# A graph layer's node stage: two of ScalarE's and one of VectorE's steps change their place in the round

## The diff under test

On ScalarE the squares of the residual go between the two gates, the squares of the state to the end of the round (now of block t-1, not t-2), and the normalisation is that of block t-4, whose shift was computed in the round before. The copy of the next block's first half goes to the front. On VectorE `add_mean`, the sum that the tanh reads, moves from behind `update` to the end of the round. `resid` gets four buffers, the store follows a round later, and the pipeline has one round more at its end.

```diff
-        resid = sb("resid", [P, 2, ROWS, D], F32)
+        resid = sb("resid", [P, 4, ROWS, D], F32)
...
-            turns(engine, step, 4, blocks - 4, blocks + 3, UNROLL)
+            turns(engine, step, 6, blocks - 4, blocks + 4, UNROLL)
...
-                if live(peeled, 3):
-                    store(t.at(-3), last_parts if peeled == blocks + 2 else P)
+                if live(peeled, 4):
+                    store(t.at(-4), last_parts if peeled == blocks + 3 else P)
...
+                if live(peeled, -1):
+                    high_x(t.at(1), 0)
                 if live(peeled, 1):
                     tanh(t.at(-1))
                 if live(peeled, 0):
                     gates(t, 0)
-                if live(peeled, -1):
-                    high_x(t.at(1), 0)
-                if peeled == 2:
-                    act.wait_ge(spread_clear, 1)
-                if peeled is None or peeled >= 3:
-                    act.wait_ge(var_set, t.n - 2)
-                if live(peeled, 2):
-                    square_state(t.at(-2))
+                if live(peeled, 3):
+                    square_result(t.at(-3))
                 if live(peeled, 0):
                     gates(t, 1)
                 if live(peeled, -1):
                     high_x(t.at(1), 1)
-                if live(peeled, 3):
-                    square_result(t.at(-3))
-                    normalise(t.at(-3))
+                if live(peeled, 4):
+                    normalise(t.at(-4))
+                if peeled == 1:
+                    act.wait_ge(spread_clear, 1)
+                if live(peeled, 1):
+                    if peeled is None or peeled >= 2:
+                        act.wait_ge(var_set, t.n - 1)
+                    square_state(t.at(-1))
...
-                if not t.below(2):
-                    dve.wait_ge(result_set, t.n - 1)
+                if not t.below(4):
+                    dve.wait_ge(result_set, t.n - 3)
...
                 if live(peeled, 1):
                     update(t.at(-1))
-                if live(peeled, 0):
-                    add_mean(t)
-                if peeled is None or peeled >= 2:
+                if peeled is None or 2 <= peeled < blocks + 3:
                     dve.wait_ge(rstd_set, t.n - 1)
                 if live(peeled, 3):
                     turn_shift(t.at(-3))
                 if live(peeled, 2):
                     residual(t.at(-2))
+                if live(peeled, 0):
+                    add_mean(t)
```

More of the change, by code:

```diff
@@ L1100, in square_result @@
                 act.wait_ge(less2_set, t.n + 1)
-                squares_of(1, resid[:, t.slot], less2[:, t.slot], spread[:, t.at(3).slot, 1]).then_inc(squared2_set, 1)
+                squares_of(1, resid[:, t.slot4], less2[:, t.slot], spread[:, t.at(3).slot, 1]).then_inc(squared2_set, 1)
             def normalise(t):
@@ L1107, in normalise @@
                 for j in range(ROWS):
-                    ins = act.activation(result[:, t.slot, j], resid[:, t.slot, j], ACT.Identity,
+                    ins = act.activation(result[:, t.slot, j], resid[:, t.slot4, j], ACT.Identity,
                                          bias=shift[:, t.slot, j:j + 1], scale=rstd[:, t.at(3).slot, 1, j:j + 1])
@@ L1230, in scale @@
                 dve.wait_ge(less1_set, t.n + 1)
-                if not t.below(2):
-                    dve.wait_ge(result_set, t.n - 1)
+                if not t.below(4):
+                    dve.wait_ge(result_set, t.n - 3)
                 for j in range(ROWS):
-                    ins = dve.scalar_tensor_tensor(out=resid[:, t.slot, j], in0=new[:, t.slot, j],
+                    ins = dve.scalar_tensor_tensor(out=resid[:, t.slot4, j], in0=new[:, t.slot, j],
                                                    scalar=less1[:, t.slot, j:j + 1], in1=gamma_ps,
@@ L1242, in residual @@
                 for j in range(ROWS):
-                    ins = dve.scalar_tensor_tensor(out=resid[:, t.slot, j], in0=resid[:, t.slot, j],
+                    ins = dve.scalar_tensor_tensor(out=resid[:, t.slot4, j], in0=resid[:, t.slot4, j],
                                                    scalar=rstd[:, t.slot, 0, j:j + 1], in1=x_beta[:, t.slot, j],
```

## The computation

```python
h = jnp.concatenate([x[row], x[col]], axis=-1)
msgs = jax.nn.silu(h @ W1.T + b1) @ W2.T + b2
agg = jax.ops.segment_sum(msgs, row, num_segments=n_nodes)
agg = agg / (cnt + 1e-08)
gi = agg @ w_ih.T + b_ih
gh = x @ w_hh.T + b_hh
i_r, i_z, i_n = jnp.split(gi, 3, axis=-1)
h_r, h_z, h_n = jnp.split(gh, 3, axis=-1)
r = jax.nn.sigmoid(i_r + h_r)
z = jax.nn.sigmoid(i_z + h_z)
n = jnp.tanh(i_n + r * h_n)
x_new = (1.0 - z) * n + z * x
...
y = gamma * (x_new - mu) / jnp.sqrt(var + 1e-05) + beta
x = _layernorm(x + y, axis=-1)
```

## Where the time went without the edit

| engine | busy, whole span | share | busy, 2000 to 2100 us |
|---|---|---|---|
| TensorE, matmul | 2222.1 us | 82% | 81.27 us |
| TensorE, weight load | 1910.9 us | 70% | 69.91 us |
| VectorE | 2028.8 us | 74% | 89.88 us |
| ScalarE | 1414.7 us | 52% | 73.50 us |
| GpSimd | 1406.2 us | 52% | 45.85 us |

### Its profile

The page is one execution under the profiler, slowest core; times in us unless marked ns, Lnnn a source line. Parts: engine busy times, 40 slices in busy tenths (PEclk is TensorE's granted clock), DMA queues, the critical chain, the costliest instruction groups (busy, mean ns, idle before and its releaser), DMA issues.

```text
span 2725.3 us, 48214 instructions
## 1 busy us (share of the span) xinstructions
PE 2222.1 (82%) x13972; PEld 1910.9 (70%) x13972; DVE 2028.8 (74%) x5181; ACT 1414.7 (52%) x3399; POOL 1406.2 (52%) x950
## 2 busy tenths in 40 slices
PE   4567689999999999986487888878887878788873
PEld 2244478999899998976476776667676667666763
DVE  5977755566566656653288888888888888888896
ACT  1144433333333333331157777777777777777776
POOL 1022245777777777775234444444444444444444
PEclk9999989999999999997799888988898989898886
DMA  8999997777777777776645555555555555555552
GB/s 330 393 393 395 395 392 195 139 141 143 137 138 144 141 136 140 143 132 112 125 170 193 193 191 191 192 192 192 192 192 192 192 192 192 192 192 192 192 193 72
DMA packets 144901, 542.93 MB, mean 199 GB/s; under 512 B 16612, under 2 KB 18918, under 8 KB 132366
## 3 DMA queue, kind: packets, MB, share of 16 engines
q1 hardware_dynamic: 97826, 414.04, 40.1%
q0 software_dynamic: 47040, 128.49, 25.3%
HBM read 259.66 MB, written 282.80 MB: 199 GB/s over the span
## 4 chain that ended last, share of the span: by engine, by line
DVE 27%; issue 12%; ACT 10%; PE 1%; DVEq 1%; ACTq 0%; POOL 0%; DMA 0%; POOLq 0%
ACT squares L1091 7%; DVE resid L1243 6%; DVE rz L1204 5%; DVE new L1222 5%; DVE resid L1234 5%; DVE nxt_lo L1194 2%; ACT nxt_hi L1078 2%; DVE cand L1213 1%; DVE cand L1208 1%; DVE var_eps L1254 1%; DVE less L1227 1%; DVE shift L1258 1%; PE nrz_ps L1163 0%; PE h_ps L1164 0%; DVEq L1202 0%
## 5 line engine op out<-in xcount | busy, mean ns | idle before, releaser
L404 POOL DMA_INDIRECT xe<-in_x_dram,gidx x392 | 393.4, 1004 | 168.4 <-issue 144.6
L1050 POOL TENSOR_TENSOR new<-x_in,cand 128x1024 f32<-128x1024 f32 x98 | 232.6, 2373 | 429.4 <-ACT cand L1082 429.4
L416 POOL DMA_INDIRECT sums<-total,sidx x196 | 313.5, 1600 | 152.5 <-DMA sums<-total,sidx 58.1
L1147 PE MATMUL turn_ps<-ident,x_in 128*128 128x128 f32 x784 | 150.4, 324 | 274.7 <-DVE nxt_lo L1194 246.8
L1108 ACT ACTIVATE result<-resid,shift,rstd 128x256 f32<-128x256 f32 x392 | 203.9, 591 | 304.8 <-DVE shift L1258 304.8
L518 ACT ACTIVATE sig<-hid_ps 128x512 f32<-128x512 f32 x98 | 58.6, 598 | 548.3 <-PE hid_ps L680 548.3
L1163 PE MATMUL nrz_ps<-hh_hi,nxt_hi 128*128 128x512 f32 x784 | 332.1, 424 | 0.0
L1163 PE MATMUL nrz_ps<-hh_hi,nxt_lo 128*128 128x512 f32 x784 | 328.4, 419 | 0.0
L1163 PE MATMUL nrz_ps<-hh_lo,nxt_hi 128*128 128x512 f32 x784 | 326.2, 416 | 0.0
L1058 POOL TENSOR_TENSOR rstd<-var_eps,minus_half 128x8 f32<-128x8 f32 x99 | 172.5, 1742 | 291.0 <-DVE var_eps L1254 290.9
L1147 PEld LDWEIGHTS turn_ps<-ident,x_in 128*128 128x128 f32 x784 | 105.5, 164 | 309.3 <-DVE nxt_lo L1194 276.9
(11 more groups left out here) (177 smaller groups left out, 7071.6 us busy)
## 6 DMA issues: line engine op xcount, KB each, us to landing
sums<-fill SPq DMA_DIRECT2D x131, 1152.0 KB, 5.8
g_in<-sums SPq DMA_DIRECT2D x97, 1536.0 KB, 7.5
x_in<-in_x_dram SPq DMA_DIRECT2D x97, 512.0 KB, 3.6
out_dram<-result SPq DMA_DIRECT2D x97, 512.0 KB, 3.0
xe<-in_x_dram,gidx POOLq DMA_INDIRECT x392, 3.7
sums<-total,sidx POOLq DMA_INDIRECT x196, 6.0
g_in<-sums SPq DMA_DIRECT2D x1, 1008.0 KB
xe<-in_L_gnn_w_hh_dram SPq DMA_DIRECT2D x1, 768.0 KB, 5.7
```

The lines of the kernel that those rows point to most:

```text
L404: pool.indirect_dma_start(out=xe[:, t.slot4, j, :], out_offset=None, in_=x[:, :], in_offset=bass.IndirectOffsetOnAxis(ap=gidx[:, t.slot4, ...
L416: pool.indirect_dma_start(out=sums[:, :], in_=total[:, t.total_slot, tile, :], in_offset=None, out_offset=bass.IndirectOffsetOnAxis(ap=sid ...
L1050: pool.tensor_tensor(new[:, t.slot], x_in[:, t.slot4], cand[:, t.slot], ALU.subtract).then_inc(diff_set, 1)
L1147: ins = pe.transpose(turn_ps[:, k, jj * P:(jj + 1) * P], x_in[:, t.slot4, 2 * h + jj, k * P:(k + 1) * P], ident[:])
```

## A guess before measuring

VectorE was taken to set the node stage's pace. A net 0.95 us a round over 94 rounds gave 89 us, less 8 us for TensorE: 2648 us predicted, range 2630 to 2678.

## Timing with the edit

The kernel now needs 4.1% less time.

The kernel after takes 2616.81 us (median of four runs, 2610.66 to 2620.87) against 2728.39 us before: a ratio of 0.959, 95% interval 0.9568 to 0.9612, or 111.6 us less. The profiled execution took 2620.87 us, with a span of 2619.1 us.

What follows compares the result with a forecast made beforehand.

Steps and rivals of the forecast that it cites:

- The main cause: VectorE before the variances: waits 1.21 us a round, 114.2 us over 94 rounds, for ScalarE's squares; moving them removes it.
- The reason given beside it: ScalarE before the normalisation: idle 291.0 us awaiting a shift of the same round; taking the previous round's shift ends this.
- The wait that the late sum opens: VectorE before the shift: the moved sum no longer covers GpSimd's root, about 0.2 us new waiting, 0.3 at most.
- The net of both: Node stage: removed wait for squares less new wait at the shift, 0.95 us a round, 94 rounds, 89 us gained.
- TensorE's 8 us: TensorE in the node stage: clock dips and a 12.5 us round leave less to catch up in; 8 us off the gain.
- The other side: Node stage: TensorE's dips make every round wait for products, pace unchanged plus longer tail, 2735 us; slower given 0.04.

## Afterwards

### Why the prediction was right on the main move and too small in size

The kernel became 111.6 us faster (2728.39 to 2616.81 us, ratio 0.959). The forecast was 2648 us, at the earliest 2630. It failed at the price of the sum's new place: it counted only what that place costs, and left out the end of the round, where it gives back about 23 us. It also took off 8 us for TensorE that nothing took.

**The main cause, forecast and shown.** VectorE, the engine that sets the pace, waited 1.2 us in each of some 95 rounds for the squares of the residual. ScalarE computed them behind its second gate and a copy, as the forecast said, and that gate needs a sum that VectorE forms in the middle of the same round. In the kernel before, ScalarE's and then VectorE's rows of one round:

```profile
2007.77 1.07 ACT L1086 ACTIVATE rz<-rz 128x1024 f32<-128x1024 f32 x1 [0.39 <-DVE rz L1204]
...
2009.20 0.51 ACT L1091 ACTIVATE squares<-resid,less 128x256 f32<-128x256 f32 x1
...
2010.69 0.49 ACT L1091 ACTIVATE squares<-resid,less 128x256 f32<-128x256 f32 x1
```

```profile
2009.47 0.68 DVE L1194 TENSOR_TENSOR nxt_lo<-turn_ps,nxt_hi 128x512 fp32r<-128x512 f32 x1
2011.38 0.17 DVE L1254 TENSOR_SCALAR var_eps<-spread 128x8 f32<-128x8 f32 x1 [1.23 <-ACT squares L1091]
```

Moving these squares between the gates took the wait away: 114.2 us of idle time before the variances became 0.0. With the squares of the residual alone put back, the kernel ran at 1.0044 of the time before, the 1.21 us wait back in every round and the whole gain gone. With ScalarE's order alone, VectorE's left as before, it ran at 0.9519, faster than the whole change.

**The reason given beside it: not the cause.** The forecast tied the late squares to ScalarE's 291.0 us of idle time before the normalisation, which waited for a shift of the same round. With the squares alone put back, the normalisation waited for nothing and the squares were as late as ever. With the normalisation alone put back into the round of its shift, behind the state's squares, the variances waited for nothing. What the later normalisation does is another thing: without it the kernel ran at 0.9803, 58 us over the kernel after, because VectorE waited 0.44 us a round for a gate behind a late tanh. The whole gain needs both moves, and the squares' place carries the most.

**The wait that the late sum opens: right.** The forecast said that moving VectorE's sum for the tanh to the end of the round would uncover GpSimd's root for 0.2 us a round, 0.3 at most. The new wait is 0.28 us (26.3 us over 94 rounds). It also said that the tanh and GpSimd's two steps would still end before the update, and they do: no wait stands there in the steady rounds.

**The net of both, 0.95 us a round or 89 us: right, with some luck.** With the sum behind the wait for the root but ahead of the residual, the kernel has these two effects and keeps the short mean at the end of the round. It ran at 0.9673 (0.9651 to 0.9694): 89 us (83 to 95) less than the 2713.13 us beside it. But each idle figure is about 0.09 us short of the true cost: in these rows a ready instruction starts about 0.09 us before the end of the one in front of it, and one that has waited doesn't. From the copy's low part (L1194 before, L1195 after) to the variances it was 1.91 us before (2009.47 to 2011.38) and is 0.59 us after (2013.59 to 2014.18): 1.32 us saved for 1.23 us of idle time. The shift likewise starts 0.45 us behind the mean in front of it (2015.75 to 2016.20), where a ready instruction follows such a mean after 0.07 to 0.08 us: 0.37 us for 0.28. In the difference the two errors cancel.

**The term left out: the end of the round, about 23 us.** This is the step that failed. The forecast counted the sum's new place as a cost alone, and read the round as 13.47 us from rounds behind the loop, where a round of the loop took 13.66 us on average. VectorE lost 0.54 to 0.57 us at each of 21 turns of the four-round loop and 0.25 us where it began, 11.7 us in all, put down to "issue" in the page's row of the gates' sum. It lost something like 0.1 us more behind the short mean that ended every round (the next sum started 0.18 us behind that mean, 2002.44 to 2002.62, where the sum for the tanh now starts 0.07 us behind it, 2018.04 to 2018.11). That mean waits for the residual just in front of it. With the sum last, 1.2 us of ready work stands at the turn, and no gap is left. Put the sum ahead of the residual and the gaps are back, with 23 us (0.9673 against 0.959). Put the short mean last but behind the sum and there is still no gap (0.9544), so the last instruction need not be long. The reading that fits all three is that a turn is hidden while ready work is queued; the traces show the gaps and not the queue. The Trainium skill, on the page "Advanced Engine Details and Errata", section "Sequencer and Instruction Queues", says that further engine instructions can be read and queued while a control instruction executes; these three traces agree. Its 108 ns for a compare and branch is a fifth of the 0.54 us that a whole turn cost here.

**TensorE's 8 us: nothing.** The forecast took 8 us off the gain because the dips of TensorE's clock would leave VectorE waiting for products in a shorter round. VectorE's waits before the sums that read products came to 0.2 us in all between 1400 and 2580 us. The granted clock was 0.95 over the middle of the stage instead of 0.90, although the engine was busy for 978 us of those 1160 instead of 939. Why it dipped less was not tried; over the kernels run here it goes roughly with the length of the round (0.88 at 13.8 us, 0.93 at 13.05, 0.94 to 0.95 at 12.4 to 12.8).

**The sum.** 2728.4 - 89 - 23 = 2616 us, against 2616.81 measured. The forecast had 89 - 8 where the runs show 89 + 23.

**The other side.** The way to a slower kernel, every round waiting for products, did not come about. A slower kernel was near in another way: the late sum alone, without ScalarE's new order, made the kernel 0.39% slower (11 us, 0.28% to 0.49%). In that trace the variances wait 1.23 us as before, and 0.28 us before the shift has come on top. So the sum's move by itself is a small loss with either order of ScalarE: the uncovered root, at 0.37 us a round some 35 us by estimate, costs more than the 23 us that the round's end gives back.

### What to carry to other kernels

When the engine that sets the pace waits for a partner, look at what stands ahead of the awaited step in the partner's order: here work that was ready stood behind a step that needs the waiting engine's own result of the same round, and moving the ready work ahead of it took the wait away. The partner's longest idle time need not be the cause. Ask of every instruction at the end of a loop's body whether ready work stands there when the loop turns; an idle time put down to "issue" that comes back at the loop's period is that cost, and moving ready work there removed it here. And price a move in both places: the sum that hid the loop's turn had hidden a root before, and with ScalarE's new order the kernel was 19 us faster with the sum left where it was.

### What was not expected of the hardware

A turn of the loop cost VectorE 0.54 to 0.57 us where the last instruction waits for the one in front of it, and nothing that the trace shows where 1.2 us of ready work stands at the turn. A small instruction that waits for its predecessor on the same engine delayed the round by about 0.12 us: with one such mean moved behind an independent sum, a round fell from 12.51 to 12.39 us. TensorE's mean granted clock rose from 0.90 to 0.95 when its work came in shorter rounds.
